# Attention's P times V turned into columns, seven expert tiles moved into the last batch's tail, and the loads at either end reordered, in a one-core decoder layer with 12 experts

### What is the reference?

```python
def attn(x):                      # 16 heads of 64, causal
    x = rmsnorm(x, w); q = x @ Wq; k, v = split(x @ Wkv)
    p = softmax(causal(q @ k.T / 8))
    return (sigmoid(x @ Wg) * (p @ v)) @ Wout
x = x + attn(layernorm(x))
x = x + retention(layernorm(x), ctx, ctx)   # 16 heads of 8, as running sums of k outer v
def ffn(x):                       # 12 experts, hidden 512, the best 3 per token
    topw, sel = top_k(x @ Wg, 3); topw = softmax(topw)
    y_e = gelu(x @ Wup[e] + bup[e]) @ Wdown[e] + bdown[e]
    return sum of topw * y_e over the 3 chosen experts
x = x + ffn(layernorm(x))
```

### What does the change do?

1. **P times V in columns.** V (64 columns of each head) is now the weights and the turned probabilities move; the two heads go to the two halves of the array's columns and of the output's partitions. The result comes out turned, so `o_turn` and `oT_out` are gone. The sums come from the exponentials' accumulator output. Gate over sum is spread over 64 columns (`ratio`), turned by TensorE next to the probabilities, and copied out with them (`pT_out` copies 512 columns instead of 384); VectorE multiplies with it (`scale_out`).
2. **First loads.** The first batch's two tiles of x are loaded by themselves, the q weights by ScalarE's queue; the statistics of the other 14 tiles and most of the split of the weights come after the first product.
3. **Seven early tiles.** A first plan, made after six batches are dispatched, holds 7 tiles that are full already. Tiles 0 to 2 are interleaved with the last batch's retention and routing, then come the others. The last batch's retention uses two PSUM banks and is added up by VectorE. There are 35 tiles, written out one by one.
4. **Biases.** Both bias tables stay on chip, and ACT and DVE read them at the expert's number, with no DMA.
5. **Result loads.** They wait only for the scatters of tiles that hold tokens.
6. **Scatters of a batch** are paced by waits on the attention of the current batch; `project` is split four and four pairs.

```diff
         def weigh(b, s):
-                for h in range(2):
-                    for qt_, blocks in ((0, (0,)), (1, (1, 2))):
-                        for n, k in enumerate(blocks):
-                            c = (qt_ * 2 + h) * VW
-                            ins = pe.matmul(ob[:, c:c + VW], pT[:, s % 2, h, k * P:(k + 1) * P],
-                                            v_sb[:, n, 2 * s + h, :], start=(n == 0), stop=(n == len(blocks) - 1))
+                for t in range(T):
+                    for h in range(2):
+                        ins = pe.matmul(ob[h * DH:(h + 1) * DH, t * P:S], v_sb[:, t, 2 * s + h, :],
+                                        pT[:, s % 2, h, t * S:(2 + t) * P], start=(t == 0), stop=(t == 1), skip_group_check=True)
...
         def turn(b, s):
+                pe.wait_ge(v_rg, at(b, PAIRS, s + 1))
+                for t in range(T):
+                    ins = pe.transpose(tb[t][:, BLOCKS * P:], rg[:, s % 2, t, :], ident[:, :])
...
+            def ratio(b, s, link):
+                dve.wait_ge(a_P, at(b, PAIRS, s + 1))
+                link(dve.reciprocal(rr[:, :, :], total[:, s % 2, :, :]))
+                dve.tensor_tensor(rg[:, s % 2, :, :].rearrange("p t (h d) -> p t h d", h=2), bc(rr[:, :, :], 3, DH),
+                                  bc(gate[:, :, 2 * s:2 * s + 2], 3, DH), ALU.mult).then_inc(v_rg, 1)
+            def scale_out(b, s):
+                dve.wait_ge(pe_PV, at(b, PAIRS, s + 1))
+                dve.tensor_tensor(oT[:, s, :, :], ob[:, 0:S].rearrange("p (t i) -> p t i", t=T),
+                                  pT[:, s % 2, :, BLOCKS * P:], ALU.mult).then_inc(v_norm, 1)
...
+            sp.dma_start(x_all[:, 0:T, :], x_v[:, 0:T, :]).then_inc(ld_x, 16)
+            sp.dma_start(wkv_sb[:, 0:H * DH], wkv[:, 0:H * DH]).then_inc(ld_wk, 16)
+            sp.dma_start(wkv_sb[:, H * DH:], wkv[:, H * DH:]).then_inc(ld_wv, 16)
+            sp.dma_start(x_all[:, T:NT, :], x_v[:, T:NT, :]).then_inc(ld_xs, 16)
...
+                if n == 0:
+                    sp.wait_ge(dispatched, (1 + (B - 2) * T * TOPK) * 16)
+                if n == EARLY:
+                    sp.wait_ge(dispatched, (1 + B * T * TOPK) * 16)
                 sp.dma_start(xg[:, u, :, :], ...)
...
+            project(None, b, range(PAIRS)).then_inc(pe_OUT, 1)
+            up(0)
+            turn_tokens(1)
+            state(b, 0, 0)
+            state(b, 0, 1)
+            down(0)
+            up(1)
+            turn_tokens(2)
+            state(b, 1, 0)
+            state(b, 1, 1)
+            down(1)
+            up(2)
+            turn_tokens(3)
+            ffn_in(b)
+            logits(b)
+            down(2)
+            counts(None, b)
...
             dve.wait_ge(a_hi_wv, 1)
             dve.tensor_tensor(wv_lo[:, :], wkv_sb[:, H * DH:], wv_hi[:, :], ALU.subtract).then_inc(v_split, 1)
+            dve.wait_ge(ld_xs, 16)
+            n1[0] += 1
+            first_stats(T, NT).then_inc(stat1, 1)
+            step(0, None, None, None, 1, chain())
+            dve.wait_ge(stat1, n1[0])
+            link1(first_moments(T, NT))
+            first_scale(T, NT)
...
-            for u in range(DEPTH):
-                sp.wait_ge(scattered[u], GROUPS * HALVES * 16)
+            for j in range(DEPTH):
+                sp.wait_ge(scattered[(EARLY + j) % DEPTH], reached[j])
```

More of the change, by code:

```diff
@@ L21 @@
 PAIRS = H // 2
-VW = DH + 1
 BLOCKS = 3
@@ L914, in down @@
                 ins.then_inc(f_dn, 1)
-            def tiles(g, first, last):
-                for u in range(DEPTH):
-                    if u < DEPTH - 1:
-                        turn_tokens(g, u + 1)
-                    elif not last:
-                        turn_tokens(after(g), 0)
-                    up(g, u)
-                    if u:
-                        down(g, u - 1)
-                    elif not first:
-                        down(back(g), DEPTH - 1)
-            turn_tokens(0, 0)
@@ new lines, in _ @@
+            state(b, 0, 1)
[11 more added lines that the diff above has]
+            counts(None, b)
+            for n in range(LAST_CHAIN, TILES):
+                if n + 1 < TILES:
+                    turn_tokens(n + 1)
+                up(n)
+                if n > LAST_CHAIN:
+                    down(n - 1)
@@ L936, in _ @@
+            down(TILES - 1)
         @block.vector
@@ L1132, in step @@
             def step(cur, prev, nxt, older, s, link):
+                if (w := lagged(cur, prev, s, 1)) and (cur is not None or s < 1):
+                    ratio(*w, link)
                 if cur is not None:
@@ L1192, in _ @@
+            b = B - 1
+            link = chain()
+            for s in range(2, PAIRS):
+                step(b, b - 1, None, None, s, link)
+                if s < 5:
+                    early_plan(s - 2, link)
+            for s in range(2):
+                step(None, b, None, b - 1, s, link)
             dve.wait_ge(v_filled, B)
             dve.tensor_copy(pad_row[:, :], filled[:, :]).then_inc(v_pad, 1)
-            batch(None, B - 1, None, chain())
+            tokens(0)
+            first_residual(b, link)
@@ new lines, in _ @@
+            tokens(1)
+            deviation(link, brs)
+            for half in range(2):
+                read_state(b, 0, half)
+                dve.wait_ge(v_ret, at(b, 4, half + 1))
+                add_state(0, half, link)
+            results(0)
+            tokens(2)
+            for half in range(2):
+                read_state(b, 1, half)
+                dve.wait_ge(v_ret, at(b, 4, half + 3))
+                add_state(1, half, link)
+            second_residual(b, link)
+            results(1)
@@ new lines, in _ @@
+            deviation(link, brs3)
+            route_a(b, link)
+            choose(link)
+            scale_third()
+            route_b(b, link)
+            route_c(b, link)
+            tokens(3)
+            late_plan(link)
+            results(2)
+            for n in range(LAST_CHAIN, TILES):
+                if n + 1 < TILES:
+                    tokens(n + 1)
+                if n > LAST_CHAIN:
+                    results(n - 1)
+                if n == EARLY:
+                    tiles_held(link)
@@ L1197, in _ @@
+            results(TILES - 1)
             fin = [0]
@@ L1236, in results @@
-            def results(g, u):
-                dve.wait_ge(f_dn, at(g, DEPTH, u + 1))
-                dve.tensor_tensor(y_sb[:, u, :, :], (zb, ob)[u % 2][:, 0:HALVES * D].rearrange("p (a d) -> p a d", a=HALVES),
-                                  bc(bdn_now[:, u, :], 1, HALVES), ALU.add).then_inc(f_y, 1)
-            def tiles(g, first, last):
-                for u in range(DEPTH):
-                    if u < DEPTH - 1:
-                        tokens(g, u + 1)
-                    elif not last:
-                        tokens(after(g), 0)
-                    if u:
-                        results(g, u - 1)
-                    elif not first:
-                        results(back(g), DEPTH - 1)
```

615 lines of the change are left out of this document (345 added, 270 removed).

### Where does the old version spend its time?

The page is one execution under the profiler, slowest core; times in us unless marked ns, Lnnn a source line. Parts: engine busy times, 40 slices in busy tenths (PEclk is TensorE's granted clock), DMA queues, the critical chain, the costliest instruction groups (busy, mean ns, idle before and its releaser), DMA issues.

```text
span 617.9 us, 13319 instructions
## 1 busy us (share of the span) xinstructions
PE 513.1 (83%) x3969; PEld 444.4 (72%) x3969; DVE 376.9 (61%) x1287; ACT 300.4 (49%) x771; POOL 271.9 (44%) x404
## 2 busy tenths in 40 slices
PE   0399999999999999999999999963209999999910
PEld 0288796887886887887887888751109999999910
DVE  5744347757757767777766764772625555565418
ACT  2266654644744645644664654510006656566600
POOL 4200014355264174184275264365323777777730
PEclk9999999999999999999999999995658999999965
DMA  7000000010010010000000000009248889888336
GB/s 258 8 1 2 1 1 2 1 34 0 0 34 0 0 34 0 0 26 9 0 21 13 0 14 22 1 25 171 41 131 240 241 236 253 233 249 231 108 100 172
DMA packets 67722, 44.99 MB, mean 73 GB/s; under 512 B 10883, under 2 KB 60599, under 8 KB 67568
## 3 DMA queue, kind: packets, MB, share of 16 engines
q1 hardware_dynamic: 53440, 35.76, 21.5%
q0 software_dynamic: 3888, 6.47, 3.1%
q10 hardware_dynamic: 10368, 2.44, 2.2%
HBM read 33.89 MB, written 12.24 MB: 75 GB/s over the span
## 4 chain that ended last, share of the span: by engine, by line
PE 45%; issue 22%; POOL 20%; DVE 6%; DMA 4%; SPq 1%; ACT 0%; POOLq 0%; DVEq 0%
POOL tokens_by_expert L463 7%; PE ob L730 6%; PE ob L912 5%; PE zb L912 5%; POOL kv L421 5%; PE sc L665 4%; PE xb L797 4%; PE sc L704 4%; PE zb L665 4%; PE xb L796 3%; POOL kq L406 3%; PE tb_a L665 2%; DVE x_all L1266 2%; PE tb_b L665 2%; POOL kq L404 2%
## 5 line engine op out<-in xcount | busy, mean ns | idle before, releaser
L530 ACT ACTIVATE qk<-zb 128x512 f32<-128x512 f32 x64 | 38.2, 597 | 125.7 <-PE zb L665 125.7
L495 POOL DMA_INDIRECT results_by_token<-y_sb,row_i x72 | 82.9, 1152 | 29.3 <-issue 29.0
L730 PE MATMUL ob<-v_sb,pT 128*128 128x65 f32 x768 | 93.6, 272 | 1.7 <-DVE o_sb L1024 1.7
L730 PEld LDWEIGHTS ob<-v_sb,pT 128*128 128x128 f32 x768 | 90.8, 192 | 1.9 <-issue 1.9
L538 ACT ACTIVATE p_sb<-sc,nmx 128x256 f32<-128x256 f32 x128 | 63.4, 495 | 0.0
L444 POOL TENSOR_TENSOR spare_p<-tri 128x1 f32<-128x1 f32 x60 | 11.5, 191 | 116.6 <-DVE xn L1080 84.8
L704 PE MATMUL sc<-qk 64*128 64x256 f32 (+1 forms) x512 | 59.8, 352 | 0.2 <-ACT qk L530 0.2
L704 PEld LDWEIGHTS sc<-qk 64*128 64x128 f32 x512 | 44.6, 188 | 14.7 <-issue 8.5
L463 POOL DMA_INDIRECT tokens_by_expert<-packed,slot_i x48 | 47.2, 982 | 13.7 <-issue 12.8
L1022 DVE RECIPROCAL rr<-ob 128x4 f32<-128x4 f32 x64 | 11.5, 179 | 67.9 <-PE ob L730 67.9
L620 ACT ACTIVATE wup_hi<-wup_sb 128x512 fp32r<-128x512 f32 x36 | 22.8, 633 | 57.1 <-issue 35.7
(11 more groups left out here) (242 smaller groups left out, 1404.9 us busy)
## 6 DMA issues: line engine op xcount, KB each, us to landing
wup_sb<-in_L_ffn_Wup SPq DMA_DIRECT2D x36, 256.0 KB
wdn_sb<-in_L_ffn_Wdown SPq DMA_DIRECT2D x36, 256.0 KB
xg<-tokens_by_expert SPq DMA_DIRECT2D x36, 129.0 KB
tokens_by_expert<-padding SPq DMA_DIRECT2D x12, 258.0 KB, 5.2
bdn_now<-in_L_ffn_bdown ACTq DMA_DIRECT2D x36, 64.0 KB
results_by_token<-y_sb,row_i POOLq DMA_INDIRECT x72
wkv_sb<-in_L_attn_Wkv SPq DMA_DIRECT2D x1, 1024.0 KB, 8.5
ctx_b<-in_ctx SPq DMA_DIRECT2D x8, 128.0 KB, 2.1
```

The costliest lines, as they stand in the source:

```text
L495: pool.indirect_dma_start(out=ys, out_offset=bass.IndirectOffsetOnAxis(ap=row_i[:, u, a:a + 1], axis=0), in_=y_sb[:, u, a, :], in_offset=None,
L530: act.activation(qk[:, :, :].rearrange("p h j -> p (h j)"), zb[:, :], ACT.Copy).then_inc(a_qk, 1)
L730: ins = pe.matmul(ob[:, c:c + VW], pT[:, s % 2, h, k * P:(k + 1) * P], v_sb[:, n, 2 * s + h, :], start=(n == 0), stop=(n == len(blocks) - 1))
```

### What were the times without the change?

| | |
|---|---|
| median of 3 runs | 623.22 us (623.05 to 625.2) |
| the profiled execution's own time | 619.63 us |
| its span, first to last instruction | 617.9 us |
| PE busy | 513.1 us, 83% |
| DVE, ACT, POOL busy | 376.9, 300.4, 271.9 us |
| mean granted TensorE clock | 0.940 of full speed |

### Faster or slower?

Change in run time: -9.7%.

Medians of the runs taken together: before 624.2 us (623.05 to 626.4), after **565.6 us** (560.7 to 565.7). The ratio is 0.903, with a 95% interval of 0.899 to 0.908. The forecast was 543.0 with a range of 524 to 575: the side is right and the value lies inside, but it stands 22.6 us above the forecast. The profiled execution is the fastest of the four, 560.69 us with a span of 558.6, where 539.4 was forecast for such an execution: 21.3 us of the 80.2 us gain are missing there. The other 1.3 us are the distance of the median from that execution, 4.9 us where 3.6 were counted.

A forecast was written before the change was run, and what follows sets the result against it. TensorE's instruction order was taken to bound the attention loop and expert tiles, chains through other engines and DMAs the start, tail and end. Terms summed to -80.2 us against 619.63, giving 539.4, plus 3.6 for the median: 543.0; range 524 to 575.

The forecast's parts named there:

- (a): P times V: column halves run together but their weight loads don't hide, +14 us, 557; chance 0.10.
- (c): Tail: the chain to the scatters doesn't get shorter, +6 to +14 us, 553; chance 0.15.
- (d): Early expert tiles don't start early, 7 x 3.43 us back, 567; chance 0.05.
- P times V, -23.7: Attention loop: each group takes 0.85 us, 0.43 less per pair, over the third stage's 55 pairs -23.7 us.
- VectorE "exchanges three instructions for three": Attention loop: VectorE's swapped instructions cost 0, covered by TensorE's own work.
- The last batch: Early plan and two VectorE operations come in between last scores and projection under TensorE's own work, 0.3 us counted.
- The last batch's end: Last scores to projection's end: result turn, its copy and lighter group -1.5 us, early plan 0.3 exposed, in all -1.2.
- First batch: First batch: lighter P times V -3.4 us, postponed statistics exposed 5.2 (bounds 0 and 7.5), together +1.8.
- Start, tail, tiles, end: First scores at 14.0 us, -13.5; chain to first late product -5.2; eight expert tiles -27.4; after last product -11.0.
- (b): P times V: column halves work serially, 1.50 us per group, +41 us, 584; chance 0.07.
- (e): P times V: each column record drains before the next, group 2.82 us, whole 667, slower than before; chance 0.03.
- The warning sign: Attention loop: TensorE below 90% busy would mean ScalarE or VectorE took over and the third term fails.

The follow-up runs named there:

- run 8: Changed kernel with the count-reading operations ahead of the expert weights in pair 1 and the first residual ahead of output scaling in pair 3: 557.77 us.
- Run 2: Changed kernel with the early plan's second and third parts between the two state readings of pairs 4 and 5 of the last batch: 561.18 us.
- run 3: Changed kernel with GpSimd's last products of keys and values waiting for the last pair's maxima: 565.71 us.
- 9: Changed kernel with GpSimd's products of keys and values as eight instructions of 256 columns instead of two of 1024: 565.32 us.
- Run 7: Changed kernel with the other 14 tiles' statistics and their chain behind the ratio and maxima of pairs 1 and 2 of the first batch: 563.34 us.
- run 5: Changed kernel with P times V issuing both products of one column half, then both of the other, instead of taking turns: 564.12 us, one run.
- run 1: Changed kernel with a pair's maxima ahead of the previous pair's ratio on VectorE: 616.35 us.
- run 4: Changed kernel with no accumulator outputs on the exponentials, a constant in place of the sums: 562.01 us.

### Why was the prediction right, and where 22 us went?

The mechanism was right: the new group costs what was forecast, the tiles run inside the tail, start and end shrink as counted. That the range holds the value is luck in part. The bounds that I had given to the forecast itself end at 560; 565.6 lies above them, and inside 575 only by the room that was made for rivals (a), (c) and (d), none of which came true.

*P times V, -23.7: the step right, the multiplication wrong.* The group costs 0.80 to 0.81 us (0.85 forecast), and in light pairs the gain is 0.46 us. "Over the 55 pairs" assumed that TensorE was the bound in all of them, since it was busy for 97% of the stage. In pairs 1 and 4 it was not: 0.5 and 0.7 us of waits per batch were in the trace before, and I did not read that view. There a lighter TensorE waits longer, and in pairs 2 and 5 it meets new waits. The six batches gave 11.5 us instead of 20.6, and reordering two chains on VectorE (run 8) brought back 1.02 us per batch of the 1.7 missing. Of the rest, its trace shows a wait of 0.9 us for the ratio in pair 2 and one of 0.3 us in pair 5.

*VectorE "exchanges three instructions for three", at 0: wrong.* Two of the old three were of 4 columns; the new ratio writes 256 and takes 0.42 us, 0.98 beside GpSimd in two pairs of a batch, and TensorE now waits for it before it can turn. Being held is not new: one of the old 4-column operations took 1.81 us beside GpSimd's products in pair 1. No run undoes this part alone, so its share is argued from the rows.

*The last batch, 6.5 us: the term was put in the wrong place.* Some 1.5 us are what every batch misses. I placed the early plan behind the last scores, "while TensorE has its own work", at 0.3 us. Its three parts stand behind pairs 2, 3 and 4 of the last batch, and the second and third ahead of the next ratio: 3.9 us of waits. Run 2 shows 3.1 of them.

*The last batch's end, +3.5 instead of -1.2 of change:* the move of GpSimd's last products ahead of the packing was not in my list of moved steps. It brings the 2.95 us wait, but that is not the whole price: TensorE is idle 4.6 us in this stage where it was 3.0, and busy 13.3 where it was 12.7, though its work got lighter by three groups. So less than half of the excess is idle time, and the rest, about 2 us as an estimate from these rows, is work at half clock. Runs 3 and 9 take the wait away and get others for it, so it is not simply to be had back. I had also counted one lighter group here, and there are three.

*First batch, +2.7.* Exposed statistics were taken at 5.2 us between 0 and 7.5, and TensorE's idle time did grow by 5.6 (7.7 instead of 2.1). The lighter work was counted over 8 groups of P times V, -3.4; the trace has 6 in this stage, before and after, since `weigh` runs two pairs behind the scores, so 0.9 us of it were never there. Run 7 takes 1.3 us of the stage away; how the rest divides is not settled.

*Start, tail, tiles, end: right.* First scores at 13.58 (14.0). From the projection to the first scatter 25.8 us (27.8) and to the first late product 46.04 (46.1). The second is luck, by two errors that cancel: the chain was shorter than I took it, and the wait behind it was not the scatters' 18.4 us but the queue of early tiles, with 4.0 us at tile 4 for the late plan. TensorE is idle for 17 us at the end, as forecast.

*Rivals.* (a) and (b) are out: column halves run together and their loads hide. (c) and (d) are out: the first late product came 46.0 us after the projection. (e) is out. The warning sign that I had named, TensorE below 90% busy in the loop, did not show: it was 264.8 of 279.1 us (95%) in the six batches, from 97%. That bound was too coarse: 2% of this stage are 6 us.

### What carries over to other kernels?

An engine that is busy 97% of a stage is the bound of the stage, not of each of its steps: before a saving per step is multiplied, the waits of that engine in one period must be listed, and a step that already waits gives nothing back. Where a cross-engine loop is tuned, a shift of about a microsecond can put small VectorE operations under a long GpSimd instruction (the margin here was 0.7 us); list those collisions before an order is changed. Work that is woven into a late stage belongs in the sum at the place in each queue where it is issued, with the name of what stands behind it.

### What did the runs show of the hardware that was not expected?

- Products in different column halves of TensorE's array pass each other: issued as 256, 128, 256, 128 columns, recorded with the four of 256 first, and the whole in 0.8 us (run 5).
- A VectorE operation of 2 columns from SBUF to SBUF (`nwt`, TENSOR_SCALAR) took 1.95 us beside a GpSimd instruction of 1024 columns (run 3), one that reads a PSUM bank 0.17 us (run 1). Not every kind is held: a reduction and a reciprocal within SBUF took 0.18 and 0.17 us beside the same products (run 1). The wait ends with the instruction under way, and is met again at the next.
- An accumulator output of ScalarE is an instruction of its own, 204 to 209 ns in the trace, of which 0.08 us lengthen ScalarE's work (run 4).
- The same program had a span of 558.6 and of 565.2 us. Waits of 1.6 and 0.4 us stand at the same place in both (up to 32.0 and 33.8 us), and the granted clock fell to 0.50 there in one and stayed at 1.00 in the other.
